# Weights' high parts written by ScalarE, weight pieces placed in VectorE's tile by a table, and routed scales taken by one GpSimd operation

## The chip, the cores and the metric

One core of a Trainium2 chip runs the kernel in one launch. The metric is device time in microseconds (us) from one execution, the median of three. Engines are named as in the profile: PE is TensorE, DVE is VectorE, ACT is ScalarE, POOL is GpSimd, SP is SyncE.

## What is computed

Two blocks, each added to `x` of shape (2, 1024, 256):

```
x = x + L0_ffn(L0_cond(x, cond))
x = x + L1_ffn(L1_cond(x, cond, W_f, W_i, W_h))

L0_cond: x scaled by the condition, times a weight, normalised by a column sum
L0_ffn : quantised x @ W_in -> gelu -> quantised @ W_out
L1_cond: two sigmoid gates and a candidate, then cumulative products and sums over the sequence
L1_ffn : out  = swiglu(x, shared_gate_up, shared_down)
         probs = softmax(x @ gate); top 2 of 8 experts, weights cw
         out += cw[e] * swiglu(x, experts_gate_up[e], experts_down[e])   for each e
swiglu(x, gu, dn): g, u = split(x @ gu.T, 2); (silu(g) * u) @ dn.T       (width 938)
```

## The kernel before

Every engine has its own program, written out by hand, and the engines wait for each other by semaphores. The order of work on an engine is the order of its code.

**The stages.** First come the 2048 tokens through L0 in four blocks of 512 (to about 103 us in the trace). Then the gates of the recurrence are made block by block (PE L1260, ACT `gates`, DVE `gate_sum`, POOL L527 to L532), and DVE runs the recurrence of batch 0 with scans (`recur`). Then 55 tiles of 128 rows go through one swiglu each. Tiles 0 to 15 are the tokens in order with the shared expert. Beside the first of them DVE finishes batch 1 of the recurrence, and from tile 6 to tile 9 it makes the rows of batch 1 (`make_rows`), the router's softmax and top 2 (`choose`, `weigh`) and the place of every row (`place`). Then POOL sends 32 groups of 128 rows into `moved_rows` by indirect DMA (L571, eight in each of tiles 9 to 12, `SENDS`). Tiles 16 to 54 are the sent rows, sorted by expert; SP loads them only when all 32 sends have landed.

**A tile k.** PE makes `gate` (12 matmuls), `up` (12) and then `down` (22) of tile k-2. ACT takes `silu` of the gate (L664), DVE multiplies it by `up` (`times_up`, L1080), ACT sums the absolute values (L669), DVE makes two scales of them (`h_scales`, L1084 to L1089), ACT writes the high half of h as fp16 in two parts (`high_h`, L677 and L680), DVE the low half (`low_h`, L1104). SP transposes both by DMA. ACT drains the output of tile k-2 into `yb`, a ring of five (`drain_y`, L687), and POOL adds it to the output by an indirect DMA (`add`, L543), one at a time: each waits until the one before has landed. All matrix products use fp16 pairs: a high part and a low part, three matmuls for a product.

**The weights.** Each expert's weights arrive as fp32 and are split in place. An expert has eight units; even units are 938 wide, odd ones 512. A unit's high part is the weight times a scale (DVE L861; for the shared expert POOL, `shared_high`, L520), its low part is what is left (DVE L865; unit 7 in three pieces, L868 to L872). The two scales come from the largest absolute weight: four reductions (`maxima`, L788), an all-reduce on POOL (`full_max`, L507) and `weight_scales` (L800 to L803). High n may be written only when low n-2 is done (`low_done`). An expert is handled in five steps, one for each tile: two of maxima, then units 0 to 2, 3 to 5, 6 and 7. `BESIDE` gives the tiles of experts 0 and 1; experts 2 to 7 follow in the loop over tiles 16 to 45 (`routed`, a hardware loop of three rounds of ten tiles). Each step has three places in DVE's tile: ahead of `h_scales`, behind `low_h`, and at the end.

```
                with splits: times_up(k); take_meta(k+1); unit; h_scales; low_h; unit; unit
```

**The scales of a row.** A row carries, beside its 256 values, its own inverse scale (INV), its routing weight (WGT) and its destination (DST). DVE copies them for the next tile in three small operations, `take_shared_meta` (L976 to L978) or `take_meta` (L1096 to L1098), for which it reads the tile's slot into a register. POOL copies the destination once more into `idx` (L538) ahead of each `add`. At tile 15 DVE's `take_meta` waits for the first routed tile's numbers.

**SP** issues loads and transposes in the order of its code: in iteration k the rows of tile k+1 (`turn_x`), the transposes of h of tile k-1 (`turn_h`), then a quarter of an expert (725 KB) where `LOAD_AT` says so: experts 4 to 7 in tiles 17 to 32, one quarter a tile.

## Time and profile before

| | |
|---|---|
| Runs of the kernel before | 713.11, 714.40, 715.41 us; median 714.4 us |
| Profiled execution: its own time | 715.92 us |
| Its span, first to last instruction | 714.1 us |
| PE busy | 568.9 us (80%) |
| DVE busy | 520.9 us (73%) |
| ACT busy | 302.5 us (42%) |
| POOL busy | 221.5 us (31%) |
| Granted PE clock, mean | 0.928 |

The profiled execution's time is 1.8 us above its span and 1.5 us above the median. Busy shares are averages over stages with different limits, so the question for each stage is which wait ends last there. A timeline row gives start, length, engine, line, operation, and in brackets how long the engine sat idle before it and what ended that.

### The profile page before, as it was taken

The numbers are of one execution on the slowest core, as the hardware profiler recorded it, in microseconds if no ns is written. First come the engines' busy times: TensorE is split into PE (matmuls) and PEld (weight loads), VectorE is DVE, ScalarE is ACT, GpSimd is POOL, SyncE is SP. The second block draws the span as 40 slices with busy tenths as digits, with TensorE's granted clock in tenths as the row PEclk, the third lists the DMA queues.
The fourth block names the chain that finished last, engine by engine and source line by source line (L and its number), as shares of the span: only waits on it lengthen the run. The fifth ranks groups of instructions, "written<-read, shape, count | busy, mean of one in ns | idle before, by whom it ended". The sixth has DMA issues, their size and how long they took to land. (4 is left out here: it accounts for less than half of the span.)

```text
span 714.1 us, 11273 instructions
## 1 busy us (share of the span) xinstructions
PE 568.9 (80%) x3068; PEld 323.7 (45%) x3069; DVE 520.9 (73%) x990; ACT 302.5 (42%) x474; POOL 221.5 (31%) x232
## 2 busy tenths in 40 slices
PE   5696989927876578777629889898888988889994
PEld 2342434416443255444305545454554545546662
DVE  1898988698687986788626778777877777874430
ACT  1688934421433225333404444444434445345541
POOL 2060003941246601166752122222222222222222
PEclk9899899975999859999959999999999999999997
DMA  8970013100234434489657989797864555557563
GB/s 286 370 271 0 1 58 153 45 29 16 42 71 63 65 65 112 101 207 209 162 107 130 174 173 176 167 186 165 173 135 81 89 85 85 85 85 122 100 106 51
DMA packets 167510, 85.71 MB, mean 120 GB/s; under 512 B 147344, under 2 KB 161424, under 8 KB 166832
## 3 DMA queue, kind: packets, MB, share of 16 engines
q1 hardware_dynamic: 157952, 73.63, 44.3%
q0 software_dynamic: 9520, 11.61, 10.9%
q8 instruction: 20, 0.33, 0.2%
q14 instruction: 18, 0.15, 0.1%
HBM read 32.07 MB, written 18.89 MB: 71 GB/s over the span
## 5 line engine op out<-in xcount | busy, mean ns | idle before, releaser
L1295 PE MATMUL ps<-weight_slots,xT 128*128 (+1 forms) x1320 | 283.6, 371 | 50.0 <-DMA xT<-moved_rows 19.5
L1295 PEld LDWEIGHTS ps<-weight_slots,xT 128*128 128x128 f16 x1320 | 130.1, 99 | 189.6 <-issue 56.2
L543 POOL DMA_INDIRECT out_rows<-yb,idx x55 | 94.0, 1708 | 299.6 <-ACT yb L687 211.5
L1319 PE MATMUL ps<-weight_slots,h_T 128*128 (+1 forms) x1155 | 140.9, 279 | 39.4 <-ACT yb L687 39.4
L1319 PEld LDWEIGHTS ps<-weight_slots,h_T 128*128 128x128 f16 x1155 | 112.1, 99 | 74.3 <-issue 54.0
L669 ACT ACTIVATE work<-work 128x938 f32<-128x938 f32 x55 | 54.2, 986 | 208.0 <-DVE work L1080 208.0
L1104 DVE SCALAR_TENSOR_TENSOR hs<-work,h_inv,hs 128x938 f16<-128x938 f32 x55 | 65.9, 1198 | 74.2 <-ACT hs L680 74.2
L677 ACT ACTIVATE hs<-work,h_inv 128x938 f16<-128x938 f32 x55 | 59.3, 1077 | 80.6 <-DVE h_inv L1087 63.0
L1080 DVE TENSOR_TENSOR work<-work,ps 128x938 f32<-128x938 f32 x55 | 61.8, 1124 | 28.4 <-PE ps L1295 23.0
L865 DVE SCALAR_TENSOR_TENSOR weight_slots<-weight_slots,wscale (+2 forms) x63 | 65.4, 1040 | 11.0 <-POOL weight_slots L520 4.3
L664 ACT ACTIVATE work<-ps,gup_inv 128x938 f32<-128x938 f32 x55 | 56.8, 1032 | 15.6 <-PE ps L1295 15.6
L788 DVE TENSOR_REDUCE part_max<-weight_slots 128x1 f32 (+2 forms) x36 | 59.0, 1655 | 0.3
L538 POOL COPY idx<-dst 128x1 int32 (+1 forms) x55 | 45.7, 831 | 0.0
L1260 PE MATMUL ps<-weight_slots 128*128 128x512 f32 x96 | 42.5, 592 | 0.0
L861 DVE TENSOR_SCALAR weight_slots<-weight_slots,wscale (+1 forms) x64 | 38.0, 593 | 1.8 <-DVE wscale L803 1.6
L571 POOL DMA_INDIRECT moved_rows<-weight_slots,slot_of x32 | 33.4, 1042 | 17.4 <-issue 13.6
L1237 PE MATMUL ps<-weight_slots 128*128 128x512 f16 x128 | 31.2, 404 | 9.0 <-DVE weight_slots L843 9.0
L1225 PE MATMUL ps<-weight_slots 128*128 128x512 f16 x128 | 30.0, 400 | 5.8 <-issue 5.8
L687 ACT ACTIVATE yb<-ps,y_scale 128x256 f32<-128x256 f32 x55 | 25.0, 454 | 7.6 <-issue 4.6
L915 DVE RECIPROCAL weight_slots<-weight_slots 128x512 f32<-128x512 f32 x8 | 26.8, 3350 | 0.1
L1260 PEld LDWEIGHTS ps<-weight_slots 128*128 128x128 f32 x96 | 17.6, 189 | 19.4 <-issue 19.2
L527 POOL TENSOR_TENSOR weight_slots<-weight_slots 128x512 f32<-128x512 f32 x8 | 11.9, 1488 | 45.5 <-DVE weight_slots L915 38.6
(181 smaller groups left out, 566.9 us busy)
## 6 DMA issues: line engine op xcount, KB each, us to landing
weight_slots<-in_experts SPq DMA_DIRECT2D x24, 725.0 KB, 5.8
weight_slots<-in_experts SPq DMA_DIRECT2D x3, 2900.0 KB, 10.2
moved_rows<-weight_slots SPq DMA_DIRECT2D x1, 5070.0 KB, 30.2
weight_slots<-in_x_t SPq DMA_DIRECT2D x4, 512.0 KB, 7.9
out_rows<-work SPq DMA_DIRECT2D x16, 128.0 KB, 1.8
h_T<-hs SPq DMA_TRANSPOSE x110, 3.1
weight_slots<-in_w_in_t SPq DMA_DIRECT2D x1, 1024.0 KB, 10.9
weight_slots<-in_w_out SPq DMA_DIRECT2D x1, 1024.0 KB, 11.2
```

What stands on the lines that cost most here:

```text
L538: G.tensor_copy(idx[:, u:u + 1].bitcast(I32), dst[:, bass.ds(i, 1)]).then_inc(idx_ready, 1)
L543: G.indirect_dma_start(out, bass.IndirectOffsetOnAxis(ap=idx[:, u:u + 1], axis=0), yb[:, u, :], None, compute_op=ALU.add).then_inc(added, 16)
L664: A(silu, gate_ps(par), ACT.Silu, scale=gup_inv[:, bass.ds(k, 1)]).then_inc(silu_ready, 1)
L669: A(work[:, 0:I], h, ACT.Abs, accum_out=h_inv[:, 0:1]).then_inc(h_summed, 1)
L677: A(hs[:, at:at + I], h, ACT.Copy, scale=h_inv[:, 2:3]).then_inc(hs_high, 1)
L788: ins = V.tensor_reduce(part_max[:, down, half:half + 1], pairs[:, :, I:PAIR] if down else pairs[:, :, 0:I], AX.XY, ALU.max, apply_absolut ...
L865: V.scalar_tensor_tensor(lo, src, by, hi, ALU.mult, ALU.subtract).then_inc(low_done, 1)
L1080: V.tensor_tensor(h.rearrange("p (b n) -> p b n", b=2), silu, up_ps, ALU.mult).then_inc(h_ready, 1)
L1104: V.scalar_tensor_tensor(hs[:, 0:I], h, h_inv[:, 2:3], hs[:, IC * P:IC * P + I], ALU.mult, ALU.subtract)\
L1260: ins = M(bank(a + g), recw[:, g, c, o * P:(o + 1) * P], x1[:, c, b * BLK:(b + 1) * BLK], start=(c == 0), stop=(c == DC - 1))
L1295: ins = M(bank(base + b, 0, HALF), xT[:, par, part * DC + c, :], Wh[:, bass.ds(at + (a + low * I + b * HALF), HALF)], start=(c == 0 and pa ...
L1319: M(bank(6, 0, D), h_T[:, par, c if part else IC + c, :], Wh[:, bass.ds(at + (a + low * DU), D)], start=(c == 0 and part == 0 and low == 0 ...
```

## The change

- The high parts of all weights are written by ACT (`weight_high`), not by DVE (experts) or POOL (shared expert). In a tile, up to three of them: one between `sum_h` and `high_h` (`HIGH_A`), the others behind `drain_y` (`HIGH_B`).
- Where each piece stands is given by a table, `STEPS`, of six parts for each of six steps; `PREP_AT` gives the tile in which an expert's steps begin. DVE's pieces stand ahead of `h_scales` (`SCALES`, `LOW_A`, the maxima of the down weights) and between `h_scales` and `low_h` (`LOW_B`, the maxima of gate and up). Nothing of the weights stands behind `low_h` any more, except at tile 6. Steps of experts 2 to 7 begin one tile earlier and end in place ahead of `h_scales` of the sixth tile.
- `low_h` waits only for the first of ACT's two high parts.
- For tiles 0 to 15 both scales are written four tiles at a time in `make_rows`. For routed tiles POOL takes both with one operation (`take_meta`, one multiply of two columns), for which POOL reads the slot. The row carries the product of the inverse scale and the weight (BOTH). The copies into `dst` and `idx` are gone: the indirect DMA takes its indices from `rowid` or `meta`, a ring of ten.
- `silu` of a routed tile waits for POOL's `take_meta`; the load of tile k's rows waits for `take_meta` of tile k-2, and from the eleventh routed tile for an add.
- ACT, DVE and POOL have all 55 tiles written out; PE keeps its loop. Matrix products, sends, loads and adds are as they were.

```diff
-STEP_UNITS = {2: range(0, 3), 3: range(3, 6), 4: range(6, UNITS)}
...
+PREP_AT = {0: 6, 1: 10}
+PREP_AT.update({e: T + 5 * e - 11 for e in range(2, E)})
...
+STEPS = {0: {MAXIMA: 0}, 1: {MAXIMA: 1}, 2: {SCALES: 0, HIGH_A: (0,), LOW_B: (0,), HIGH_B: (1, 2)},
...
+SHARED_HIGH = {1: (0,), 2: (1,), 4: (2,), 5: (3,), 6: (4,), 7: (5, 6)}
...
-            def shared_high(units):
-                pool.wait_ge(wscale_ready, 1)
...
+            def take_meta(k):
+
+                j = k - T
+                v = pool.value_load(tile_slot[0:1, k:k + 1], min_val=0, max_val=E - 1) + 1
+                pool.wait_ge(meta_in[j % 2], 16 * (j // 2 + 1))
+                pool.wait_ge(winv_kept, min(j // 5 + 3, E + 1))
+                G.tensor_tensor(invs[:, :, k:k + 1], meta[:, j % METAS, 0:2].unsqueeze(2), winv[:, :, bass.ds(v, 1)],
+                                ALU.mult).then_inc(meta_ready, 1)
...
-                G.tensor_copy(idx[:, u:u + 1].bitcast(I32), dst[:, bass.ds(i, 1)]).then_inc(idx_ready, 1)
...
+                if T <= k + 1 < KT:
...
+                    take_meta(k + 1)
                 if k >= 2:
-                    pool.wait_ge(meta_ready, k - 1)
-                    add(k - 2, (k - 2) % RING)
...
+                    add(k - 2)
...
+            def weight_high(slot, v, n):
+
+                src, hi, _ = unit_views(slot, n)
+                act.wait_ge(wscale_ready, v + 1)
+                act.wait_ge(low_done, v * UNITS + n + 1)
+                A(hi, src, ACT.Copy, scale=wscale[:, n % 2:n % 2 + 1]).then_inc(high_done, 1)
...
-                act.wait_ge(meta_ready, k + 1)
+                if k < T:
+                    act.wait_ge(meta_shared, k + 1)
+                else:
+                    act.wait_ge(meta_ready, k - T + 1)
...
-                    if high:
-                        dve.wait_ge(low_done, v * UNITS + (n + 1))
-                        V.tensor_scalar(hi, src, wscale[:, n % 2:n % 2 + 1], None, ALU.mult).then_inc(high_done, 1)
...
-                dve.wait_ge(hs_high, k * 2 + 2)
+                dve.wait_ge(hs_high, k * 2 + 1)
...
+            for k in range(KT):
                 times_up(k, k == 0)
-                if k + 1 < T:
-                    take_shared_meta(k + 1)
...
+                before_scales(k)
...
                 h_scales(k)
+                if k != LOGITS:
+                    before_low(k)
                 low_h(k, (k - 1) % 2, 16 * ((k - 1) // 2 + 1) if k else None)
```

DVE in tile 14, before, where expert 1 is in its second step of units (L976 to L978 are `take_shared_meta`, L861 a high part, L865 a low part):

```order
L1080 TENSOR_TENSOR work<-work,ps 128x938
L976 TENSOR_TENSOR gup_inv<-weight_slots,winv 128x1
L977 COPY out_wgt<-winv 128x1
L978 COPY dst<-rowid 128x1
L861 TENSOR_SCALAR weight_slots<-weight_slots,wscale 128x512
L865 SCALAR_TENSOR_TENSOR weight_slots<-weight_slots,wscale 128x512
L1084 TENSOR_SCALAR h_inv<-h_inv 128x1
L1087 RECIPROCAL h_inv<-h_inv 128x1
L1089 SCALAR_TENSOR_TENSOR y_scale<-h_inv,gup_inv,out_wgt 128x1
L1104 SCALAR_TENSOR_TENSOR hs<-work,h_inv,hs 128x938
L861 TENSOR_SCALAR weight_slots<-weight_slots,wscale 128x938
L865 SCALAR_TENSOR_TENSOR weight_slots<-weight_slots,wscale 128x938
```

And the same tile in the changed kernel (L1092 is `times_up`, L871 a low part, L1106 `low_h`):

```order
L1092 TENSOR_TENSOR work<-work,ps 128x938
L871 SCALAR_TENSOR_TENSOR weight_slots<-weight_slots,wscale 128x938
L871 SCALAR_TENSOR_TENSOR weight_slots<-weight_slots,wscale 128x512
L1096 TENSOR_SCALAR h_inv<-h_inv 128x1
L1099 RECIPROCAL h_inv<-h_inv 128x1
L1100 TENSOR_TENSOR y_scale<-h_inv,invs 128x1
L871 SCALAR_TENSOR_TENSOR weight_slots<-weight_slots,wscale 128x938
L1106 SCALAR_TENSOR_TENSOR hs<-work,h_inv,hs 128x938
L1092 TENSOR_TENSOR work<-work,ps 128x938
```

The three small copies and the high parts are gone from DVE, and all low parts stand ahead of `low_h`.

ACT in tile 12, before, from one `silu` (L664) to the next:

```order
L664 ACTIVATE work<-ps,gup_inv 128x938
L669 ACTIVATE work,h_inv<-work 128x938
L677 ACTIVATE hs<-work,h_inv 128x938
L680 ACTIVATE hs<-work,h_inv 128x84
L687 ACTIVATE yb<-ps,y_scale 128x256
L664 ACTIVATE work<-ps,gup_inv 128x938
```

And in the changed kernel (L682 is `silu`, L695 and L698 `high_h`, L705 `drain_y`, L646 `weight_high`):

```order
L682 ACTIVATE work<-ps,invs 128x938
L687 ACTIVATE work,h_inv<-work 128x938
L646 ACTIVATE weight_slots<-weight_slots,wscale 128x938
L695 ACTIVATE hs<-work,h_inv 128x938
L698 ACTIVATE hs<-work,h_inv 128x84
L705 ACTIVATE yb<-ps,y_scale 128x256
L646 ACTIVATE weight_slots<-weight_slots,wscale 128x512
L646 ACTIVATE weight_slots<-weight_slots,wscale 128x938
L682 ACTIVATE work<-ps,invs 128x938
```

One high part of 938 stands ahead of `high_h`, and a 512 and a 938 stand between `drain_y` and the next `silu`.

POOL in two routed tiles, before:

```order
L538 COPY idx<-dst 128x1
L540 ISA
L543 DMA out_rows<-yb,idx 2176x256
L538 ISA
L538 COPY idx<-dst 128x1
L540 ISA
L543 DMA out_rows<-yb,idx 2176x256
```

And in the changed kernel (L537 and L540 are `take_meta`):

```order
L540 TENSOR_TENSOR invs<-meta,winv 128x2
L548 DMA out_rows<-yb,meta 2176x256
L537 TENSOR_LOAD tile_slot
L537 ISA x2
L540 ISA
L540 TENSOR_TENSOR invs<-meta,winv 128x2
L548 DMA out_rows<-yb,meta 2176x256
```

The copy of the index is gone, and the scales of the next tile stand ahead of each add, so behind the add of the tile before it.

## Rows read from the trace of the kernel before

**Rows 1.** The page: its first line and the busy time of the engines.

```profile
span 714.1 us, 11273 instructions
...
PE 568.9 (80%) x3068; PEld 323.7 (45%) x3069; DVE 520.9 (73%) x990; ACT 302.5 (42%) x474; POOL 221.5 (31%) x232
```

**Rows 2.** Windows: five tiles with weight steps, then five tiles without.

```profile
442.14:484.90 42.76, 37.20 (x230) 21.83 (x228) 32.98 (x64) 18.51 (x30) 9.89 (x11) 1.00 0.80 173
655.00:691.10 36.10, 36.10 (x232) 22.42 (x231) 15.04 (x40) 19.13 (x31) 8.86 (x10) 1.00 0.64 102
```

**Rows 3.** Timeline of ACT: silu of tiles 16 and 54 (start, length, idle).

```profile
376.04 1.04 ACT L664 ACTIVATE work<-ps,gup_inv 128x938 f32<-128x938 f32 x1 [2.44 <-PE ps L1295]
...
692.08 1.04 ACT L664 ACTIVATE work<-ps,gup_inv 128x938 f32<-128x938 f32 x1 [0.46 <-PE ps L1295]
```

**Rows 4.** Groups by line on DVE, 400 to 650 us.

```profile
L865 DVE SCALAR_TENSOR_TENSOR weight_slots<-weight_slots,wscale x41 | 41.4, 1009 | 6.0 <-DVE weight_slots L861 0.9
L1104 DVE SCALAR_TENSOR_TENSOR hs<-work,h_inv,hs 128x938 f16<-128x938 f32 x30 | 35.9, 1197 | 40.5 <-ACT hs L680 40.5
...
L861 DVE TENSOR_SCALAR weight_slots<-weight_slots,wscale x47 | 27.7, 590 | 1.4 <-DVE wscale L803 1.3
...
L1096 DVE TENSOR_TENSOR gup_inv<-meta,winv 128x1 f32 (+1 forms) x29 | 4.5, 155 | 0.4 <-issue 0.3
```

**Rows 5.** Groups by line on ACT: 400 to 650 us, then 110 to 181 us.

```profile
L677 ACT ACTIVATE hs<-work,h_inv 128x938 f16<-128x938 f32 x30 | 32.3, 1077 | 35.6 <-DVE h_inv L1087 34.8 <-DMA h_T<-hs 0.8
...
L634 ACT ACTIVATE weight_slots<-ps,bia 128x512 f32<-128x512 f32 x8 | 5.5, 689 | 0.0
```

**Rows 6.** Timeline, opening: POOL, then DVE, then PE.

```profile
127.98 1.72 POOL L520 TENSOR_SCALAR weight_slots<-weight_slots,wscale 128x938 f16<-128x938 f32 x2
...
129.07 3.30 DVE L865 SCALAR_TENSOR_TENSOR weight_slots<-weight_slots,wscale 128x938 f16<-128x938 f32 x2 [3.33 <-POOL weight_slots L520]
...
141.65 3.47 DVE L926 TENSOR_TENSOR_SCAN weight_slots<-weight_slots,cond 128x1024 f32<-128x1024 f32 x1 [3.10 <-POOL weight_slots L530]
...
153.53 2.35 DVE L926 TENSOR_TENSOR_SCAN weight_slots<-weight_slots,cond 128x1024 f32<-128x1024 f32 x1
...
163.28 1.09 PE L1245 MATMUL ps<-ident,weight_slots 128*128 128x128 f32 x4 [15.30 <-DVE weight_slots L942]
```

**Rows 7.** Timeline of DVE: tile 2, tile 5.

```profile
201.79 0.46 DVE L976 TENSOR_TENSOR gup_inv<-weight_slots,winv 128x1 f32<-128x1 f32 x1
...
205.80 1.20 DVE L1104 SCALAR_TENSOR_TENSOR hs<-work,h_inv,hs 128x938 f16<-128x938 f32 x1 [1.28 <-ACT hs L680]
...
235.99 2.53 DVE L976 TENSOR_TENSOR gup_inv<-weight_slots,winv 128x1 f32<-128x1 f32 x1
```

**Rows 8.** Timeline of DVE: times_up of tiles 8 and 9.

```profile
283.21 1.13 DVE L1080 TENSOR_TENSOR work<-work,ps 128x938 f32<-128x938 f32 x1 [0.29 <-issue]
...
296.71 1.12 DVE L1080 TENSOR_TENSOR work<-work,ps 128x938 f32<-128x938 f32 x1
```

**Rows 9.** Timeline of POOL and PE: first send, an add among sends, tile 16.

```profile
306.98 1.01 POOL L571 DMA_INDIRECT moved_rows<-weight_slots,slot_of  x1 [3.52 <-DVE weight_slots L1062]
...
318.63 1.61 POOL L543 DMA_INDIRECT out_rows<-yb,idx  x1 [0.90 <-POOL idx L538]
...
371.25 0.96 PE L1295 MATMUL ps<-weight_slots,xT 128*128 x2 [19.46 <-DMA xT<-moved_rows]
```

**Rows 10.** POOL adds: two in a row; landings 376 to 443, 443 to 521, 650 to 700.

```profile
506.48 1.82 POOL L543 DMA_INDIRECT out_rows<-yb,idx  x1 [7.35 <-ACT yb L687]
...
514.09 1.55 POOL L543 DMA_INDIRECT out_rows<-yb,idx  x1 [5.59 <-DMA out_rows<-yb,idx]
...
DMA to landing us min/median/max: 3.6/6.3/8.9
...
DMA to landing us min/median/max: 4.9/6.8/7.1
...
DMA to landing us min/median/max: 4.5/4.7/5.1
```

More of the change, by code:

```diff
@@ L327, in adaln_ffn_moe @@
         hT_lo_in = [sem(f"hT_lo_in{u}") for u in range(2)]
-        meta_in = [sem(f"meta_in{u}") for u in range(RING)]
+        meta_in = [sem(f"meta_in{u}") for u in range(2)]
+        meta_shared = sem("meta_shared")
         meta_ready = sem("meta_ready")
@@ L554, in _ @@
                         .then_inc(hid_ready, 1)
+                if T <= k + 1 < KT:
+                    if k + 1 == T:
+                        pool.wait_ge(owner_ready, 1)
+                    take_meta(k + 1)
                 if k >= 2:
-                    pool.wait_ge(meta_ready, k - 1)
-                    add(k - 2, (k - 2) % RING)
-                for e, step in BESIDE.get(k, ()):
-                    if step == 1:
+                    add(k - 2)
+                for e, half in prep(k, MAXIMA):
+                    if half == 1:
                         full_max(e + 1)
@@ L572, in _ @@
                                          rows[:, t, :], None).then_inc(sent, 16)
-            with pool.Fori(0, ROUNDS) as q:
-                for u in range(LOOP):
-                    add(tile_at(q, u - 2), (T + u - 2) % RING)
-                    if u % RING == 1:
-                        full_max(q * 2 + (FIRST_LATE + 1 + u // RING))
-            for i in range(T + ROUNDS * LOOP - 2, KT):
-                add(i, i % RING)
+            for i in range(KT - 2, KT):
+                add(i)
         @block.scalar
@@ L686, in drain_y @@
                 act.wait_ge(yscale_ready, i + 1)
-                A(yb[:, u, :], bank(6, 0, D), ACT.Copy, scale=y_scale[:, bass.ds(i, 1)]).then_inc(y_ready, 1)
+                A(yb[:, u, :], bank(6, 0, D), ACT.Copy, scale=y_scale[:, i:i + 1]).then_inc(y_ready, 1)
             for u in range(4):
                 act.wait_ge(stored[u], 16 * T // 4)
-            for k in range(T):
+            for k in range(KT):
                 silu_of(k, k % 2, k == 0)
@@ L695, in _ @@
                     act.wait_ge(consts, CONSTS)
+                for e, units in prep(k, HIGH_A):
+                    for n in units:
+                        weight_high(e, e + 1, n)
                 high_h(k, (k - 1) % 2, 16 * ((k - 1) // 2 + 1) if k else None)
@@ L1129, in _ @@
                     make_rows(T // 2)
-                    for e, step in beside:
-                        weight_step(e, step, 1)
+                    before_low(k)
                     keep_logits(1)
@@ L1134, in _ @@
                     make_rows(T // 2 + 4)
-                if k not in EARLY_LOW and k != LOGITS:
-                    for e, step in beside:
-                        weight_step(e, step, 1)
                 if k < 4:
@@ L1141, in _ @@
                     recur_rest(1, k - 4, k == 4)
-                if k in EARLY_LOW:
-                    for e, step in beside:
-                        weight_step(e, step, 1)
                 if k == CHOOSE:
@@ L1151, in _ @@
                     place()
-                for e, step in beside:
-                    weight_step(e, step, 2)
-            def routed(q, u, splits):
-                k = tile_at(q, u)
-                times_up(k)
-                if splits or u + 1 < KT - T - ROUNDS * LOOP:
-                    v = (u + 1) % RING
-                    take_meta(tile_at(q, u + 1), v, (meta_in[v], (ring_at(q, u + 1) + 1) * 16), scales_of(tile_at(q, u + 1)))
-                half, step = divmod(u, RING)
-                e = q * 2 + (FIRST_LATE + half)
-                if splits:
-                    if step == 0:
-                        dve.wait_ge(ld_late[half], (q + 1) * (16 * PAIRS))
-                    weight_step(e, step, 0)
-                h_scales(k)
-                low_h(k, (u - 1) % 2, (pair_at(q, u - 1) + 1) * 16)
-                if splits:
-                    weight_step(e, step, 1)
-                    weight_step(e, step, 2)
-            with dve.Fori(0, ROUNDS) as q:
-                for u in range(LOOP):
-                    routed(q, u, True)
-            for u in range(KT - T - ROUNDS * LOOP):
-                routed(ROUNDS, u, False)
         @block.tensor
```

167 lines of the change are left out of this document (71 added, 96 removed).

## Prediction

> **What bounds the kernel now.** I read the page first, then windows of single stretches, then the timeline of each engine, and the groups by line last. The page gives a span of 714.1 us with PE busy for 568.9 [rows 1]. That is an average over stages. Two windows of five tiles each say more [rows 2]. Tiles without weight work take 36.10 us for five, 7.21 each, and PE is busy for all of it: that is PE's own work, the floor. Five tiles with weight work take 42.76 us, 8.55 each, and PE is idle for 5.6. DVE is busy for 32.98 there, so it is not full by busy time. The groups by line show why it sets the pace anyway [rows 4]: ahead of each of 30 `low_h` DVE sits for 1.35 us (40.5 / 30) until ACT has written both high parts, and the weight pieces behind `low_h` then push the next `times_up` back. A late `times_up` makes ACT's sum, the high half and the drain of `y` late, and PE waits for that drain before `down`. ACT has room: 18.51 busy of 42.76 [rows 2]. So in tiles 16 to 46 a gap-ridden DVE chain is the bound, behind them PE.
>
> Ahead of tile 16 another chain rules. Tile 16 needs all 32 sends landed; PE sat 19.46 us for its rows and started at 371.25 [rows 9]. The sends start when the placing is done, at 306.98 [rows 9]. That moment hangs on DVE: the recurrence, tiles 0 to 9, the router. What shortens DVE's chain ahead of 307 us, or POOL's from 307 to 366, moves everything behind it.
>
> **The sum, part by part.** A to D move the start of tile 16, E is the stretch behind it.
>
> A, the opening. DVE waits 3.33 us for POOL's first shared high parts and 3.10 for POOL's decay, and POOL's four high parts stood ahead of that decay [rows 6]. With them on ACT, which waits for PE between the blocks of gates, both waits shrink. Step by step: the two low parts start at 125.8, not 129.07, and take 1.9 instead of 3.30 where nothing contends; the next sum and reciprocal end near 132.6. The third high part stands on ACT behind the gates of the fifth block and is there near 134.3 by my estimate, so DVE waits some 1.7 us for it. POOL's fourth decay ends near 136.3, and the first scan starts at about 136.4 instead of 141.65: 5.2. The scans met POOL too, 3.47 against 2.35 when alone [rows 6]; I count 1.1 for the later pieces that no longer do. A = -6.3. Bounds: -3 (POOL's decay chain moves by one high part only) and -8.
>
> B, tiles 0 to 5. DVE is full here. `low_h` no longer waits for the second high part, 84 wide: 0.3 of the 1.28 us wait, six times, 1.8. The three small copies go. Their first takes 0.46 in tiles 1 to 3 and 2.53 in tile 5, both beside a POOL operation [rows 7]; with the other two that is 0.25 in tile 0, 0.9 in each of three tiles, 2.8 in tile 5, none in tile 4, where DVE waits for POOL anyway: 5.7 in all. But the next DVE operation may meet the same POOL operation. Bounds 0 and 5.7; I take the middle, 2.8. B = -4.6. The Trainium skill ("SBUF — State Buffer", Who interferes with whom) says that a VectorE instruction with two SBUF inputs and a GpSimd instruction that reads SBUF exclude each other for a whole instruction, so the block would pass to the scan that follows and B would be -1.8. The 2.53 us row agrees that such a block exists; it can't show who inherits it.
>
> C, tiles 6 to 9. Tile 8 lasts 13.5 us from `times_up` to `times_up` [rows 8]: three high parts of 0.59 go, 1.8, and the low parts of units 1 and 2 (2 x 1.0 [rows 4]) move to tile 9 and no longer delay the router's weights. The first low part now waits for ACT, but inside the wait of `low_h`: -3.8. Tile 9 gets those two pieces back ahead of `h_scales`, of which about 0.8 us show in ACT's chain; its small copies go: +0.5. In tiles 6 and 7 a reduction moves from ahead of `h_scales`, one moves ahead of `low_h`: -0.5. C = -3.8, bounds 0 and -5.
>
> D, the sends. Among them stand three adds, each with a copy of the index and 0.90 us idle behind it [rows 9]. Both go: about 1 us each. D = -3, bounds -1 and -5. Tiles 10 to 15 must be through by then; they were done 19 us early [rows 9], and they speed up as well.
>
> A to D: -17.7. Tile 16 starts near 353.5.
>
> E, tiles 16 to 54. The silu of tile 16 starts at 376.04, that of tile 54 at 692.08 [rows 3]: 316.0 us for 38 tiles. DVE per tile with weight work: 8.55 less 0.92 of high parts (27.7 over 30 tiles [rows 4]), less 0.45 of copies (three like L1096 at 0.15 [rows 4]), less the 1.35 us wait, into which a low part or a reduction is now put: 5.8. ACT per five tiles: 18.51 plus four high parts of 938 at 1.08 and four of 512 at 0.69 [rows 5]: 25.6 of 36. Its hardest tile has 3.8 us of its own work (19.13 / 5) and 1.08 + 0.69 + 1.08 of high parts: 6.7, below 7.21. POOL: 9 us plus a small operation a tile. None reaches 7.21, so PE bounds every tile: 38 x 7.21 = 274.0, a gain of 42.0. The hold of buffers allows it: `times_up` may come 3 us late before PE's next `up` needs it.
>
> What comes next in line is the chain of adds. One add must land before the next is issued. Where quarters of experts are loaded beside it an add lands in 6.8 us (median), without loads in 4.7 [rows 10]. With 0.8 from landing to issue the period is 7.6 (506.48 to 514.09 [rows 10]), harmless at 8.5 us a tile, but above 7.21. The loads stand beside 16 tiles. They will be denser by 8.55 / 7.21, so I take a landing of 7.05, a period of 7.85. POOL then falls behind by 16 x 0.64 = 10.2 us. The scales of tile k stand on POOL behind the add of tile k-4, and silu waits for them; that slack is some 5 us (a tile of 7.2 less 1.6 for the add's issue and an estimated 0.8 for the operation). Cost: +5. Bounds: 0 (the landing stays at 6.3) and +13 (7.5). E = -37.
>
> The end: the last drains and two serial adds, 22 us, stay.
>
> Sum: -17.7 - 37 = -54.7 on 714.1, a span of 659.4. The execution's own time was 1.8 above its span: 661.2. It lay 1.5 above the median of 714.4, so I forecast **660 us** for the median. A measurement of this kernel tells about 0.3% (2 us) from no change.
>
> **The rivals.**
>
> R1: the adds bound the loaded tiles. If the landing goes to 8.0 us, the period is 8.8 and 16 x 1.59 - 5 = 20 us are lost, not 5: 675. At 8.9, the longest landing of the trace [rows 10], 9.7 x 16 gives 35 lost: 690. For it: the landing rose by 2.1 us with loads, and traffic gets denser. Against it: both medians with loads stayed at 6.3 to 6.8, though the first of them holds the spread's end. The Trainium skill ("DMA: Bandwidth & Descriptors", Latency and other measured facts) gives HBM access as 0.2 us on average and 2 us at high load; the rows, 4.7 to 6.8, agree with that step, and by it no more would come.
>
> R2: ACT gets late. A high part of 938 costs 1.08 us there [rows 5] and some 0.7 on DVE; it stands ahead of `high_h`, others ahead of silu. If half of their 7.1 us per expert showed in the pace, 6 experts x 3.5 = 21: 681. For it: silu to silu through `times_up` is one chain in the hardest tile, 6.7 us of ACT plus 1.1 of DVE and the semaphores, 8.2, above 7.21. Against it: the two lightest tiles of five give it back, and PE's slack is 3 us. The Trainium skill ("ScalarE: Activation LUTs", Rules for kernel authors) says to use VectorE, not ScalarE, for a plain multiply, which speaks against this change. The rows agree on the price, but the price is paid where ACT was idle.
>
> R3: tile 16 does not start earlier, because something other than DVE's chain times the sends, such as the DMA rings or the blank rows. E alone: 677.
>
> R4, slower: the adds bound every tile. If a landing took 8.9 us in all of tiles 16 to 54, the period of 9.7 would give 38 x 9.7 = 369 instead of 316, +53 - 17.7 = +35: 749. It decides from a mean landing of 8.0 (a period of (316 + 17.7) / 38 = 8.8). Against it: 4.7 without loads [rows 10], for more than half of these tiles.
>
> R5: the change cancels itself, by two of the above at once: within 2 us of 714.
>
> **Chances.** Forecast 0.60 (its own range 649 to 670: A to E at their bounds), R1 0.17, R2 0.09, R3 0.08, R4 0.04, R5 0.02. The range 648 to 683 takes in R1 to 8.5, R2 and R3, and leaves out R4, R5 and the ends: below 2 in 10. Faster: 0.60 + 0.17 + 0.09 + 0.08 = 0.94. Same 0.02. Slower 0.04.
>
> **What would show it.** Window of five tiles with weight work in the new profile: 36 to 39 us, PE without gaps after tile 33, at 2.4 GHz. `low_h` waits under 0.5 us on ACT. The first scan near 136.4, the first send near 292, tile 16 near 353.5. Adds: a run of "DMA out_rows" releasers among tiles 17 to 33, silu released by POOL there. Wrong if: PE idles in tiles 33 to 45 (R2); loaded tiles above 8 us (R1); the first send later than 300 (A to C); a gap of over 57 us from first send to tile 16 (D).

## The result and the profile after

The changed kernel takes 712.33 us (median of 20 runs, 707.98 to 716.60), the kernel before 715.05 us beside it (20 runs). The ratio is 0.9961, interval 0.9942 to 0.9979: 0.4% faster, where 660 us were forecast. The profiled execution is the slowest of those runs (716.6 us, span 714.3), 4.3 us above their median, so the stages below are compared between spans of 714.1 and 714.3, and what they show as lost is some 4 us more than the median execution lost.

The page of the kernel after, its first line and busy times; against [rows 1] DVE has lost 59.5 us of work and ACT has gained 58.4, as the change says.

```profile
span 714.3 us, 10498 instructions
...
PE 572.9 (80%) x3068; PEld 329.2 (46%) x3069; DVE 461.4 (65%) x768; ACT 360.9 (51%) x546; POOL 207.9 (29%) x209
```

**The opening came as forecast.** Timelines of DVE, POOL and PE of the kernel after: the first scan, the first send, the first product of tile 16. They answer to [rows 6, 9].

```profile
136.20 3.47 DVE L940 TENSOR_TENSOR_SCAN weight_slots<-weight_slots,cond 128x1024 f32<-128x1024 f32 x1 [1.87 <-POOL weight_slots L530]
...
290.64 1.00 POOL L581 DMA_INDIRECT moved_rows<-weight_slots,slot_of  x1 [3.72 <-DVE weight_slots L1073]
...
358.21 6.98 PE L1256 MATMUL ps<-weight_slots,xT 128*128 x24 [15.86 <-DMA xT<-moved_rows]
```

The scan starts 5.45 us sooner, the first send 16.3. Tile 16 starts only 13.0 sooner, so 3.3 are lost among the sends.

**The routed tiles did not.** Windows of the kernel after: tiles 28 to 32, then the same five late tiles as in [rows 2]. The columns are PE, PEld, DVE, ACT, POOL busy, then PE's clock, DMA share, GB/s.

```profile
479.09:526.03 46.94, 38.87 (x232) 23.34 (x230) 27.37 (x43) 25.05 (x39) 10.48 (x11) 0.93 0.75 158
655.00:691.10 36.10, 36.10 (x232) 22.43 (x231) 13.51 (x25) 19.12 (x31) 9.99 (x10) 1.00 0.69 102
```

Without weights nothing has changed: 36.10. With weights five tiles take 46.94, more than the 42.76 of before, though DVE now has only 27.37 of work. No engine is full. From tile to tile this is not even: the silu of tiles 28 to 32 start at 479.09, 486.60, 493.22, 499.70 and 506.24, and the next at 526.03. Four tiles take some 7 us, the fifth takes 19.79. Six tiles are like that (17, 22, 27, 32, 37, 42), between 15.1 and 19.8 us; over 7.21 each they lose 63.3. Here is one, tile 27, in the timeline of all engines. A bracket gives the idle time before the row and what ended it.

```profile
461.77 1.54 POOL L548 DMA_INDIRECT out_rows<-yb,meta  x1 [5.42 <-DMA out_rows<-yb,meta]
...
462.15 2.46 PE L1280 MATMUL ps<-weight_slots,h_T 128*128 x21
...
471.33 0.37 POOL L515 PARTITION_ALL_REDUCE all_max<-own_max  x1 [8.02 <-issue]
471.74 0.17 DVE L809 TENSOR_SCALAR winv_now<-all_max 128x2 f32<-128x2 f32 x1 [8.25 <-POOL all_max L515]
...
472.14 1.08 ACT L646 ACTIVATE weight_slots<-weight_slots,wscale 128x938 f16<-128x938 f32 x1 [7.54 <-DVE wscale L811]
...
475.04 4.09 PE L1280 MATMUL ps<-weight_slots,h_T 128*128 x21 [5.51 <-ACT yb L705]
...
478.82 0.19 POOL L540 TENSOR_TENSOR invs<-meta,winv 128x2 f32<-128x2 f32 x1 [7.12 <-issue]
...
479.09 1.04 ACT L682 ACTIVATE work<-ps,invs 128x938 f32<-128x938 f32 x1 [2.72 <-issue]
...
480.22 1.13 DVE L1092 TENSOR_TENSOR work<-work,ps 128x938 f32<-128x938 f32 x1 [4.67 <-ACT work L682]
```

Read it as a chain. POOL issues the add at 461.77, and then does nothing for 8.02 us that the profile could name ("issue") before an all-reduce of 0.37. The numbers it needs were ready at 460.0. DVE's `weight_scales` waits 8.25 us for it, ACT's high part waits for the scale, `high_h` and the drain of `y` stand behind that high part, and PE waits 5.51 for the drain. Then POOL again does nothing for 7.12 us before a `take_meta` of 0.19, and silu, `times_up` and all behind them wait for that. (The row of silu itself names no releaser, but it starts 0.08 us after `take_meta` ends.) Two silent gaps of POOL, one on each side of the all-reduce, make the long tile. PE loses on its clock as well: the same 21 matmuls of `down` took 2.46 us at 462.15, at a granted clock of 1.00, and take 4.09 at 475.04, behind the idle time, at 0.57 (near the lower level, 1.2 GHz). Here that is hidden, as they end when POOL's second gap does. The groups by line say the same in sums. First those of the kernel before, then those of the kernel after: idle PE ahead of `gate` and `up` fell from 50.0 us to 33.6, and ahead of `down` (L1319, now L1280), where PE waits for the drain, it rose from 39.4 to 57.3.

```profile
L1295 PE MATMUL ps<-weight_slots,xT 128*128 (+1 forms) x1320 | 283.6, 371 | 50.0 <-DMA xT<-moved_rows 19.5
...
L1319 PE MATMUL ps<-weight_slots,h_T 128*128 (+1 forms) x1155 | 140.9, 279 | 39.4 <-ACT yb L687 39.4
```

```profile
L1256 PE MATMUL ps<-weight_slots,xT 128*128 (+1 forms) x1320 | 283.9, 372 | 33.6 <-DMA xT<-moved_rows 16.4 <-issue 8.0 <-DVE work L1092 5.3
L1280 PE MATMUL ps<-weight_slots,h_T 128*128 (+1 forms) x1155 | 150.1, 290 | 57.3 <-ACT yb L705 57.3
...
L646 ACT ACTIVATE weight_slots<-weight_slots,wscale 128x938 f16<-128x938 f32 x72 | 62.7, 893 | 57.7 <-DVE wscale L811 47.7 <-DVE weight_slots L871 9.3
...
L540 POOL TENSOR_TENSOR invs<-meta,winv 128x2 f32<-128x2 f32 x39 | 26.4, 676 | 43.9 <-issue 43.9
```

39 operations of `take_meta` wait 43.9 us, but not evenly: six of them have 7.0 to 7.6 each, the other 33 next to nothing.

**The trace of before had this in it.** POOL's timeline of the kernel before, in its opening and at the second and third expert:

```profile
28.30 0.41 POOL L486 PARTITION_ALL_REDUCE small<-small  x1 [14.02 <-DVE small L771]
35.72 6.16 POOL L491 TENSOR_SCALAR weight_slots<-weight_slots,bia 128x2048 f32<-128x2048 f32 x2 [7.00 <-issue]
...
54.51 0.41 POOL L502 PARTITION_ALL_REDUCE wtop<-wtop  x1 [5.83 <-issue]
...
118.61 1.26 POOL L527 TENSOR_TENSOR weight_slots<-weight_slots 128x512 f32<-128x512 f32 x1 [6.93 <-issue]
...
334.21 0.90 POOL L507 PARTITION_ALL_REDUCE all_max<-own_max  x1
```

All-reduce to TENSOR_SCALAR: 7.00 us of "issue". Back: 5.83. All-reduce to TENSOR_TENSOR: 6.93. But the all-reduce at 334.21, with only copies and indirect DMAs between it and the one before, has no idle time at all. In the routed tiles of before POOL never did arithmetic. Idle time put down to "issue" is no proof by itself: adds of the routed tiles have 6 to 7 us of it too (6.74 ahead of the one at 444.90), with no arithmetic near. What counts is which kinds of operation stand on the two sides.

### The profile page after: what moved, and what is told of

Same layout as the page of the kernel before. It is cut to its first block and busy times, and to the rows that moved or that the text cites. A ratio compares the mean times of both kernels' runs of the same rounds, so it can differ in the third digit from the quotient of the medians.

```text
span 714.3 us, 10498 instructions
## 1 busy us (share of the span) xinstructions
PE 572.9 (80%) x3068; PEld 329.2 (46%) x3069; DVE 461.4 (65%) x768; ACT 360.9 (51%) x546; POOL 207.9 (29%) x209
## 5 line engine op out<-in xcount | busy, mean ns | idle before, releaser
L1256 PE MATMUL ps<-weight_slots,xT 128*128 (+1 forms) x1320 | 283.9, 372 | 33.6 <-DMA xT<-moved_rows 16.4
L1280 PE MATMUL ps<-weight_slots,h_T 128*128 (+1 forms) x1155 | 150.1, 290 | 57.3 <-ACT yb L705 57.3
L1280 PEld LDWEIGHTS ps<-weight_slots,h_T 128*128 128x128 f16 x1155 | 117.3, 103 | 93.3 <-issue 67.1
L1092 DVE TENSOR_TENSOR work<-work,ps 128x938 f32<-128x938 f32 x55 | 61.9, 1126 | 90.1 <-ACT work L682 48.0
L548 POOL DMA_INDIRECT out_rows<-yb,meta x39 | 68.1, 1745 | 171.4 <-ACT yb L705 129.4
L646 ACT ACTIVATE weight_slots<-weight_slots,wscale 128x938 f16<-128x938 f32 x72 | 62.7, 893 | 57.7 <-DVE wscale L811 47.7
L1106 DVE SCALAR_TENSOR_TENSOR hs<-work,h_inv,hs 128x938 f16<-128x938 f32 x55 | 65.6, 1193 | 38.1 <-ACT hs L695 19.6
L695 ACT ACTIVATE hs<-work,h_inv 128x938 f16<-128x938 f32 x55 | 59.0, 1073 | 47.2 <-DVE h_inv L1099 29.7
L682 ACT ACTIVATE work<-ps,invs 128x938 f32<-128x938 f32 x55 | 56.8, 1033 | 32.0 <-issue 17.4
L871 DVE SCALAR_TENSOR_TENSOR weight_slots<-weight_slots,wscale 128x938 f16<-128x938 f32 (+1 forms) x63 | 63.0, 1024 | 8.7 <-ACT weight_slots L646 8.7
L798 DVE TENSOR_REDUCE part_max<-weight_slots 128x1 f32<-128x1024 f32 (+1 forms) x36 | 59.4, 1657 | 1.0
L548 POOL DMA_INDIRECT out_rows<-yb,rowid x16 | 30.3, 1893 | 57.8 <-ACT yb L705 46.9
L540 POOL TENSOR_TENSOR invs<-meta,winv 128x2 f32<-128x2 f32 x39 | 26.4, 676 | 43.9 <-issue 43.9
L515 POOL PARTITION_ALL_REDUCE all_max<-own_max x9 | 4.1, 460 | 95.9 <-issue 50.1
L705 ACT ACTIVATE yb<-ps,y_scale 128x256 f32<-128x256 f32 x55 | 25.0, 454 | 7.4 <-issue 4.4
```

What stands on the lines that cost most here:

```text
L548: G.indirect_dma_start(out, bass.IndirectOffsetOnAxis(ap=where.bitcast(U32), axis=0), yb[:, i % RING, :], None, compute_op=ALU.add).then_i ...
L646: A(hi, src, ACT.Copy, scale=wscale[:, n % 2:n % 2 + 1]).then_inc(high_done, 1)
L682: A(silu, gate_ps(par), ACT.Silu, scale=invs[:, 0, k:k + 1]).then_inc(silu_ready, 1)
L695: A(hs[:, at:at + I], h, ACT.Copy, scale=h_inv[:, 2:3]).then_inc(hs_high, 1)
L798: ins = V.tensor_reduce(part_max[:, down, half:half + 1], pairs[:, :, I:PAIR] if down else pairs[:, :, 0:I], AX.XY, ALU.max, apply_absolut ...
L871: V.scalar_tensor_tensor(lo, src, by, hi, ALU.mult, ALU.subtract).then_inc(low_done, 1)
```

## The experiments

The theory, S: GpSimd pays 6 to 8 us whenever it changes between an all-reduce and an arithmetic operation, in either direction, and copies and DMAs don't count as a change. The rivals: P, the place in POOL's queue costs it (at first: where the table puts the all-reduce; later: any further operation there); R, the read of the tile's slot into a register costs it. In the code below lines are shortened, and `...` marks what is left out.

### Scales taken by VectorE

```
-                G.tensor_tensor(invs[:, :, k:k + 1], meta[...], winv[...], ALU.mult)     # POOL, ahead of add(k-2)
+                V.tensor_tensor(invs[:, :, k:k + 1], meta[...], winv[...], ALU.mult)     # DVE, behind times_up(k)
```

> The changed kernel with the scales of a routed row taken by DVE (one multiply) instead of POOL; POOL then has only adds, sends and all-reduces from tile 16 on. Theory S (switch of kind: POOL pays 6 to 8 us whenever a TENSOR_TENSOR follows an all-reduce, and again when an all-reduce follows a TENSOR_TENSOR): the six stalls of 15 to 20 us go, each tile of the loop near 7.2 to 7.5 us; tiles 16 to 54 take some 275 to 285 us instead of 329.5, total 660 to 668. The switch at the weight copy among the sends stays (7.5 us). Rival P (place: the table puts the all-reduce behind an add and too close to the scales that need it): the stalls stay, total 705 to 715. Rival R (register read of the slot on POOL): goes too, as under S.

665.61 us, ratio 0.9326 (0.9298 to 0.9353). Silu of tile 16 to silu of tile 54 takes 279.0 us, against 329.5 in the kernel after and 316.0 before. The window of tiles 28 to 32:

```profile
455.88:492.01 36.13, 35.81 (x230) 22.19 (x229) 27.97 (x48) 24.83 (x39) 8.21 (x6) 1.00 0.99 203
```

One operation of some 0.2 us a tile, moved to the other engine, is worth 46.7 us. POOL's `take_meta` is the loss, and P in its first form (the stalls stay, 705 to 715) falls. S and R are not told apart yet. One gap is still in the stretch: the all-reduce of tile 17 comes after POOL's multiply among the sends, with 6.12 us of "issue", and that tile takes 12.99 us.

### The other multiply taken off GpSimd as well

Among the sends, for the second choice, POOL multiplied the weights by INV at step 11, right behind the second expert's all-reduce. Now DVE does it in `place`, and POOL copies as it did before.

```
-                        G.tensor_tensor(rows[:, :, BOTH:BOTH + 1], rows[:, :, INV:INV + 1], r1[:, 5, :].unsqueeze(2), ALU.mult)
+                        G.tensor_copy(rows[:, :, BOTH:BOTH + 1], r1[:, 5, :].unsqueeze(2))
...
+                V.tensor_tensor(r1[:, 5, :].unsqueeze(2), rows[:, :, INV:INV + 1], r1[:, 5, :].unsqueeze(2), ALU.mult)
```

> As the run before, and the second weights are multiplied on DVE while placing, so that POOL only copies them among the sends. Theory S: the 7.5 us idle between the all-reduce and the multiply among the sends goes, so tile 16 starts 6 to 8 us earlier than in the run before; total 652 to 661. Rivals P and R: no difference to the run before beyond 2 us.

656.69 us, ratio 0.918 (0.9165 to 0.9195), 8.9 below the run above. From the first send to the first product of tile 16: 60.2 us, against 66.5 with the multiply, 67.6 in the kernel after and 64.3 before. The stretch from silu 16 to silu 54 is 278.4 us. The reason stands in two rows of the kernel after, where POOL's multiply has 7.55 us of "issue" behind the all-reduce:

```profile
318.54 0.91 POOL L515 PARTITION_ALL_REDUCE all_max<-own_max  x1
...
327.00 1.13 POOL L578 TENSOR_TENSOR weight_slots<-weight_slots,r 128x16 f32<-128x16 f32 x1 [7.55 <-issue]
```

### The kernel before with a tiny multiply behind six all-reduces, and with a copy there

```
                         full_max(q * 2 + (FIRST_LATE + 1 + u // RING))
+                        G.tensor_tensor(scrap[:, 0:2], spare[:], spare[:], ALU.mult)
```

> The kernel before with one tiny TENSOR_TENSOR (128x2, on spare columns) on POOL behind each of the six late all-reduces. Theory S: that operation costs 7 us of idle POOL, and the next all-reduce 6 to 8 us, for which DVE waits: 5 experts x 6 to 13 us, total 744 to 780. Rival P or R: total 714 to 718, the operation itself takes 0.2 us.

746.54 us, ratio 1.0452 (1.0432 to 1.0472): six operations on 128x2 numbers that nobody reads cost 32 us. The control has `G.tensor_copy(scrap[:, 0:2], spare[:])` in the same place:

> The kernel before with one GpSimd COPY of 128x2 numbers (a scratch tile) behind each of the six late all-reduces: the same places as the run that had a TENSOR_TENSOR there and took 32 us more. Theory S (GpSimd pays some 6 us when it changes between an all-reduce and an arithmetic operation, and a COPY is no such change): within 0.3% of before, no idle of over 1 us ahead of a COPY or behind it. Theory P (any further operation at that place of GpSimd's queue costs it, because it holds up the add and all that waits for GpSimd): about 746 us again.

715.49 us, ratio 1.0011 (0.9997 to 1.0026). POOL's timeline, first with the multiply, then with the copy:

```profile
444.38 0.37 POOL L510 PARTITION_ALL_REDUCE all_max<-own_max  x1 [7.84 <-issue]
451.79 0.25 POOL L581 TENSOR_TENSOR scrap<-spare 128x2 f32<-128x2 f32 x1 [7.04 <-issue]
...
494.80 0.37 POOL L510 PARTITION_ALL_REDUCE all_max<-own_max  x1 [8.25 <-issue]
```

```profile
437.68 0.89 POOL L510 PARTITION_ALL_REDUCE all_max<-own_max  x1
438.44 0.26 POOL L581 COPY scrap<-spare 128x2 f32<-128x2 f32 x1
```

P falls in its second form too, and S stands. R can't be what costs the 32 us either, as this multiply reads no register of its own. The gaps behind the six all-reduces are 6.9 to 8.8 us, the five ahead of the later ones 6.6 to 8.3. Between the multiply at 451.79 and the all-reduce at 494.80 stand copies and adds of five tiles, and the change is still paid: copies and DMAs neither cost it nor reset it.

### The changed kernel, its operation a copy

```
-                G.tensor_tensor(invs[:, :, k:k + 1], meta[...], winv[:, :, bass.ds(v, 1)], ALU.mult)
+                G.tensor_copy(invs[:, :, k:k + 1], winv[:, :, bass.ds(v, 1)])
```

This kernel leaves out the multiplication by the row's own numbers, so it computes something else; only its time is used.

> The changed kernel with POOL's take_meta as a COPY: same slot read into a register, same waits, same place, but it copies the weight scales and leaves out the multiplication by the row's own numbers. Theory S: a COPY does not switch, as in the kernel before, so the stalls go: 655 to 670. Rival R (register read) and rival P (place): stalls stay, 705 to 715.

665.54 us, ratio 0.932 (0.9303 to 0.9337): the same as with VectorE taking the scales, though the operation stays on POOL, in its place, with its register and its waits. R falls. Only the kind of the operation was wrong.

### The experts' high parts given back to VectorE

With the two changes of kind gone, the faster kernel (656.69) can say what the change's other parts are worth, by undoing them one at a time.

```
-                for e, units in prep(k, HIGH_A): ...weight_high(e, e + 1, n)         # ACT, and HIGH_B
...
+                        V.tensor_scalar(hi, src, wscale[:, n % 2:n % 2 + 1], None, ALU.mult)   # DVE, ahead of the low part
```

> The fastest kernel so far (the change, with the scales' operation off GpSimd, and without GpSimd's second multiply) with ONE part of the change undone: the high parts of the experts' pieces are written by VectorE again, one tensor_scalar ahead of each low part, and ScalarE writes none of them; the shared weights' high parts stay on ScalarE. 56 operations come back to VectorE. Theory L (VectorE's load was what the routed tiles of before lost their time to, as the prediction had it): the 35 tiles with weights go back to about 8.3 us each, +35 us, 690 us, and tiles 6 to 11 give back some 5 us more: 690 to 696. Theory Q (the order of the table is what counts, the engine does not): VectorE is busy 27.9 of 36.2 us in five tiles, and 8 more operations of 0.5 to 1.0 us still fit: within 5 us of 656.7.

661.39 us, ratio 0.9252 (0.9235 to 0.9269). The operations that came back are 64, eight for each of eight experts, not 56:

```profile
L851 DVE TENSOR_SCALAR weight_slots<-weight_slots,wscale 128x938 f16<-128x938 f32 x64 | 38.0, 594 | 0.0
```

DVE is busy for 502.0 us instead of 465.4, and these 36.6 us more cost 4.7. The stretch from tile 16 to 54 takes 279.8 us, against 278.4. L falls for this kernel, where the table fills DVE's waits. No run took the load away where they are empty; the windows of that case stand further down.

### The holes emptied, the longer wait, and both

A hole is DVE's wait ahead of `low_h`; in the changed kernel the table sets weight pieces into it. All three runs start from the kernel of 661.39 us.

```
+                low_h(k, ...)
                 if k != LOGITS:
                     before_low(k)
-                low_h(k, ...)
```

> The kernel in which VectorE writes the experts' high parts (661.4 us, ScalarE relieved), with ONE further part of the change undone: the pieces that the table sets between the scales and low_h stand behind low_h again, so the hole in which VectorE waits for hs high (1.35 us a tile in the kernel before) is empty. Theory H (the filled hole is what brings the routed tiles of before from 8.3 to 7.3 us): the idle time ahead of low_h comes back to 1.1 to 1.4 us a tile and the time is 675 to 695. Theory W (VectorE had 4.6 us of slack in 36, so the order is worth little, and it is the small copies and the shorter wait for the first high part that count): within 4 us of 661.4.

677.14 us, ratio 0.948 (0.945 to 0.951): +15.7. In the profiled executions (span +14.0) 9.1 of it stand in tiles 16 to 54 and 3.5 between tile 6 and the first send. 1.8 stand ahead of tile 0, where the edit changes nothing: that stage varies, the first scan starts between 135.65 and 138.51 us in all kernels with the changed opening.

```
-                dve.wait_ge(hs_high, k * 2 + 1)
+                dve.wait_ge(hs_high, k * 2 + 2)
```

> The same base (661.4 us), with ONE other part of the change undone: low_h waits for both high parts of hs again, rather than for the first alone (0.3 us later a tile). Theory H: the wait lies in a filled hole, so nothing in the routed tiles, and at most 0.3 x 6 = 1.8 us in tiles 0 to 5: 661 to 664. Theory W: 0.3 us a tile over the 30 or so loaded tiles and more: 668 or later.

664.96 us, ratio 0.9294 (0.9267 to 0.9321): +3.6, and none of it in tiles 16 to 54 (279.3 us). Tiles 0 to 5 take 4.2 us more, where 1.8 at most were expected. The longer wait itself gives 0.25 us a tile. The rest is in tiles 1 to 3: there `low_h`, a little later now, starts just behind a POOL operation (L532), and takes 2.11 us instead of 1.20. In the base it started first, and POOL's operation was the long one. POOL and DVE in tile 1, first the base, then this run:

```profile
186.64 1.20 DVE L1091 SCALAR_TENSOR_TENSOR hs<-work,h_inv,hs 128x938 f16<-128x938 f32 x1 [0.66 <-ACT hs L681]
186.75 2.22 POOL L532 TENSOR_TENSOR weight_slots<-weight_slots 128x512 f32<-128x512 f32 x1
```

```profile
189.96 1.27 POOL L532 TENSOR_TENSOR weight_slots<-weight_slots 128x512 f32<-128x512 f32 x1
190.10 2.11 DVE L1091 SCALAR_TENSOR_TENSOR hs<-work,h_inv,hs 128x938 f16<-128x938 f32 x1 [0.92 <-ACT hs L684]
```

> Both of the two edits at once on the same base: pieces behind low_h, and low_h waits for both high parts: VectorE's routed tile then has the order of the kernel before, less two small copies and one reduction's place. Theory H: a further 0.3 us a tile that the empty hole no longer hides, 30 tiles, 8 to 11 us above the kernel with the empty hole alone: 685 to 705. Theory W: the sum of what the two single edits cost.

689.19 us, ratio 0.9646 (0.9619 to 0.9673): +27.8, more than 15.7 + 3.6. The stretch takes 279.8, 288.9 and 296.5 us with nothing, the hole, and both undone. Groups by line on DVE, 400 to 600 us, `low_h` in the base, with empty holes, and with both:

```profile
L1091 DVE SCALAR_TENSOR_TENSOR hs<-work,h_inv,hs 128x938 f16<-128x938 f32 x27 | 32.2, 1192 | 4.3 <-ACT hs L681 3.3 <-DMA h_T<-hs 1.0
```

```profile
L1091 DVE SCALAR_TENSOR_TENSOR hs<-work,h_inv,hs 128x938 f16<-128x938 f32 x26 | 31.1, 1196 | 28.3 <-ACT hs L681 28.3
```

```profile
L1091 DVE SCALAR_TENSOR_TENSOR hs<-work,h_inv,hs 128x938 f16<-128x938 f32 x25 | 29.9, 1196 | 33.6 <-ACT hs L684 33.6
```

0.16 us a tile with filled holes, 1.09 and 1.34 without; [rows 4] had 1.35. H stands in its main point: in the routed tiles the hole is what cost (+9.1 us), and a longer wait costs only where nothing fills it (+7.6 on the empty hole, -0.5 on the filled one). Outside them it missed what the wait costs in tiles 0 to 5.

### The sends: two tries that brought nothing

In the fastest kernel POOL's all-reduce of the second expert stood behind all sends of step 10, and DVE waited 10.90 us for it in tile 12. It was moved among them (ahead of send 13), and then the sends were set in three steps of 12, 12 and 8 as well.

```
+                    if n == 13:                 # second run: n == 16
+                        full_max(2)
...
-SENDS = {9 + n: range(8 * n, 8 * n + 8) for n in range(4)}
+SENDS = {9: range(0, 12), 10: range(12, 24), 11: range(24, 32)}      # second run alone
```

> The fastest kernel so far with one thing moved: the second expert's all-reduce, which stands behind all sends of step 10 in GpSimd's queue (its input is ready at 306.7, it runs at 319.1, and VectorE waits 10.9 us for it), now stands behind the fourth send of step 10. Theory G (GpSimd's own work, 32 sends and the adds among them, sets tile 16): tile 12 goes on some 6 us sooner, but the last send and tile 16 stay within 1 us, and so does the time. Theory V (the wait of VectorE and of the tiles sets tile 16): tile 16's first product and the end come 4 to 7 us sooner.

> As the run before it (the all-reduce among the sends), and the 32 sends stand in three steps of 12, 12 and 8 rather than four of 8, so that one add of 1.9 us fewer is among them. Theory G: the last send and tile 16 come 2 to 4 us sooner than in the fastest kernel so far, 653 to 655 us. Theory V, or a new wait (tiles 12 and 13 now wait for adds that stand behind more sends): no change, or up to 5 us slower.

660.10 us (0.9231; 0.9213 to 0.925) and 658.79 us (0.9207; 0.9178 to 0.9235), against 656.69. In the first, tile 13's silu starts 6.4 us sooner (318.13, not 324.57) and the last send 2.8 us later (347.06, not 344.23), so V falls. G (GpSimd's queue sets tile 16) fits that, but its numbers missed: the first run was to stay within 1 us and took 3.4 more, the second was to be 2 to 4 us faster and is not (its runs, 654.67 to 660.90, overlap those of the base, 655.00 to 657.86). In the second the last send came 3.9 us later (its first send was 1.4 late already), as POOL sat idle ahead of its copy (3.40 us) and of one send (2.88) for longer than an add takes (1.6). What sets those waits stays open.

### The all-reduce ahead of the add

```
-                if k >= 2: add(k - 2)
                 for e, half in prep(k, MAXIMA): ...full_max(e + 1)
+                if k >= T: add(k - 2)                       # below tile 16 as it was
```

> The fastest kernel so far (656.7 us: the change, with the scales' operation on VectorE and without GpSimd's second multiply) with one line moved: from tile 16 on the expert's all-reduce stands in GpSimd's queue ahead of that tile's add rather than behind it. Theory C (the chain of adds, slow where quarters of experts are loaded, delays the next expert's scales through GpSimd's queue): in the run of the base the input of the reduction was ready at 399.79 and the reduction ran at 405.44, behind an add that waited 7.61 us for the landing of the one before; tile 21 took 11.1 us. The reduction then runs within 1 us of its input, no tile lasts over 9 us, and the time is 652 to 655. Theory N (those tiles lose their time to the adds themselves, or to their rows' landing): within 1.5 us of 656.7.

653.74 us, ratio 0.9137 (0.9114 to 0.9159), the fastest of all. POOL's timeline of the kernel of 656.69 us and of this one, at the same expert:

```profile
404.42 1.55 POOL L539 DMA_INDIRECT out_rows<-yb,meta  x1 [7.61 <-DMA out_rows<-yb,meta]
405.44 0.88 POOL L515 PARTITION_ALL_REDUCE all_max<-own_max  x1
```

```profile
398.17 1.13 POOL L515 PARTITION_ALL_REDUCE all_max<-own_max  x1 [3.81 <-DVE own_max L793]
399.47 1.55 POOL L539 DMA_INDIRECT out_rows<-yb,meta  x1 [0.16 <-issue]
```

The input was ready at 399.95 in the first and at 397.96 in the second: 5.5 us of waiting behind an add are gone. No tile takes over 8.7 us, the stretch from tile 16 to 54 takes 274.8 us, next to the floor of 38 x 7.21 = 274.0, and C stands.

## Why the prediction was wrong, step by step

| step | forecast | measured in the kernel after |
|---|---|---|
| A to C, to the first send | -14.7 | -16.3 |
| D, first send to tile 16 | -3 | +3.3 |
| E, silu 16 to silu 54 | -37 | +13.5 |
| sum | -54.7 | +0.5 (the spans: +0.2) |

E's +13.5 is that of the slowest execution; the median one is 4.3 us shorter.

**A to C** held in their sums. The scan was foreseen at 136.4 and came at 136.20 (135.65 to 138.51 in the later runs, so part of the exactness is luck). A gave 6.4 at tile 0's `times_up` (6.3 foreseen), tiles 0 to 5 gave 6.0 (B, 4.6 foreseen), the rest 3.9 (C, 3.8). B's two terms were mis-sized: 1.8 for the shorter wait and 2.8 for the copies, but undoing the wait alone gave 4.2 back, because `low_h` then met POOL's operation. The prediction's other value for B, 1.8, because the block by POOL would pass to the next operation, did not come either. In tile 5 the block did pass on in part: the copy of 2.53 us is gone, and the scan behind it takes 3.29 us in the kernel after, not 2.33. C came from both of its sources: from tile 6 to the first send it is 56.3 us before and 52.3 after; with the experts' high parts back on DVE it is 54.6, against 53.1 in its base. So the high parts are worth 1.5 of it, and the rest goes with the pieces' new places and the copies, which no run told apart.

**E failed at one sentence: "POOL: 9 us plus a small operation a tile."** The operation was priced by its duration. It is 0.19 to 0.8 us long, and that was never the cost. The cost is what it does to the all-reduce next to it: 6.1 to 8.6 us ahead of one and 7.0 to 7.6 us behind it, once for each of six experts, at a place where DVE, ACT and PE wait one after the other. Against the kernel with the scales on DVE that is 50.5 us of 329.5 in the profiled executions, and 46.7 between the medians, more than the gain that was forecast for E. The rows to see it stood in POOL's timeline of before, idle times put down to "issue"; since idle time of an engine off the path costs nothing I passed over them, and did not ask what operations they lay between. The Trainium skill ("GPSIMD Engine Reference", section Instruction dispatch) says that the first call to a freshly loaded kernel of this engine pays a load of about 6 us, measured as 5.95, with no visible instruction in the profile. The rows here, 5.8 to 8.8, start at that size and go above it, and agree in that nothing shows. That the gaps are such loads, repeated at every change, is a guess; no row here names it.

**D failed by the same thing.** The copies of the index and the idle time behind them went, as foreseen. But the multiply that the change gives POOL among the sends stands in no term of D, and it came with a gap of 7.55 us. Without it the gap from first send to tile 16 is 60.2, 4.1 less than before, where 3 less were foreseen.

**The rest of E was the right sum for partly wrong reasons.** Without the change of kind the stretch is 278.4 us (279.0 with the one gap that was left in it), and 279 was forecast (274.0 + 5). That these agree is in part luck. I had DVE's work and the wait ahead of `low_h` as equals in it. The runs put 1.4 us of this stretch on the high parts (279.8 against 278.4) and 16.7 on the filled hole and the shorter wait together. Of the 37.6 between 316.0 and 278.4 that leaves 19.5 (316.0 to 296.5) for what was not undone: the small copies, POOL's index copies, and which pieces stand in which tile. So for more than half of E's gain no run showed which part of the change brought it. The traces say where it lies. Tiles 28 to 32, first before, then with hole and long wait undone:

```profile
477.80:520.42 42.62, 37.42 (x233) 22.11 (x230) 33.73 (x67) 18.51 (x31) 9.86 (x11) 1.00 0.81 175
```

```profile
463.23:503.57 40.34, 37.11 (x233) 22.29 (x232) 32.26 (x57) 18.52 (x32) 9.55 (x6) 1.00 0.86 187
```

DVE is idle ahead of `low_h` for some 8 us in both, and its work and these waits together fill the window but for a microsecond at most. So where the hole is empty DVE's own work still sets the pace, as the prediction had it: of the 2.3 us between the two, 1.5 are work that DVE no longer has. It is only with the hole filled that this work costs next to nothing. The +5 for the chain of adds was near in size (3.6: 278.4 to 274.8 once the all-reduce no longer stands behind an add) but not in its path: the late add did not hold silu, it held the next expert's all-reduce. Nor did the landings slow to the 7.05 us that the term took: beside the loads their median stayed at 6.5 to 6.7 in the kernel of 656.69 us.

**The rivals.** R1 as written (loaded tiles bound by the adds, above 8 us) did not happen: once the gaps are gone, tiles 17 to 32 take 7.5 us each (656.69 us), and 7.3 with the all-reduce ahead of the add. R2 did not either: with ACT at 24.83 of 36.13 PE is busy for 35.81. R3 and R4 were not it. R5, two things cancelling the gain, gave the right time with chance 0.02, but that is luck: it named none of the mechanisms that did it. Of the signs under "Wrong if", PE idle in tiles 33 to 45 and loaded tiles above 8 us (9.4 in the window) both came, but they were tied to R2 and R1, which were not the cause. The sign for D, a gap of over 57 us from first send to tile 16, was mis-set: the forecast itself has 353.5 - 292 = 61.5, and the kernel without the multiply has 60.2. And with every term at its bound the sum gives 647 to 680 us, not 649 to 670.

## What to carry to other kernels

Before giving an engine one more operation, read its own timeline for idle time put down to "issue" and list the kinds of operation on both sides; on GpSimd keep arithmetic and all-reduces in separate stretches, and use a copy, a DMA or another engine where they would alternate. An idle hole ahead of a wait can be worth more than a lower load: here filling it brought 15.7 us with the short wait and 24.2 with the long one (689.19 against 664.96), where 36.6 us less work on the same engine, with the hole filled, brought 4.7. The two go together: with the hole empty the engine's work counts in full. And where a queue holds an operation that others wait for behind one that waits for a landing, exchange the two.

## What the runs showed of the hardware that was not expected

- The change between an all-reduce and TENSOR_TENSOR or TENSOR_SCALAR costs GpSimd 5.8 to 8.8 us, in both directions, again each time, with nothing recorded but "issue". COPY and indirect DMAs cost nothing in these places and don't undo it. Other operations were not tried.
- `low_h` on DVE takes 2.11 us instead of 1.20 when it starts 0.14 us behind a TENSOR_TENSOR of POOL; when it starts 0.11 us ahead, POOL's takes 2.22 instead of 1.27. So 0.25 us more of waiting cost 1.2 us in each of tiles 1 to 3.
- The kernel after varies more from run to run (707.98 to 716.60 in 20 runs) than the kernel before beside it (713.11 to 716.96 in 20); that this comes from the length of the gaps, 6.07 to 8.60 ahead of the all-reduces of one execution, is a guess.
